# A graph attention layer: destination picks at full height with two key banks, and rows gathered earlier in the node and output stages

## The chip, the core and the metric

The kernel runs on one core of a Trainium2 chip. Its time is the device time of one launch in microseconds (us); a median of several runs is given, and one more execution is taken apart by the hardware profiler. The engines are PE (TensorE, the matrix engine), DVE (VectorE), ACT (ScalarE), POOL (GpSimd) and SP (SyncE, which here only starts transfers). Each has its own instruction stream, and semaphores tie the streams together. DMA transfers are started from the queues of SP, ACT and POOL.

## What is computed

A layer of a graph network: 12500 nodes with 128 features, 212500 edges sorted by their destination, 8 heads of 16 features. Cut to what matters:

```python
h = maximum(layernorm(x), 0)
q, v = h @ Wq.T + bq, h @ Wv.T + bv           # per node
k = edge_attr @ Wk.T + bk                     # per edge
qs, qd = q[src], q[dst]
in_m, out_m, diag_m = sum(qs*k), sum(qd*k), sum(qs*qd)   # per edge and head
score = (softmax_by_dst(in_m/4) + softmax_by_dst(out_m/4)
         + softmax_by_dst(diag_m/4)) * edge_weight ** lam
att = segment_sum(score * v[dst], dst)
out = x + leaky_relu(att @ Wo.T + bo, 0.1)
```

Since `v[dst]` is the same for all edges of a destination, the sum of the scores is taken per destination and head, and v is multiplied in afterwards.

## The kernel before

**Three stages** run one after the other, with a barrier between them. The *node stage* (`node_pass`) takes the nodes in 14 steps of 7 tiles of 128: layernorm, ReLU and one projection to q and v, which go to the tables `q_tab` and `v_tab` in memory. Besides, it prepares the edges: the destinations `dst_rows` are loaded with their predecessors, and from them come the marks where a segment begins, the powered edge weights (`pa_tab`) and, for each edge, how far its destination lies behind the first destination of its tile of 128 edges (`near_tab`, bf16). POOL makes the first casts and the differences for this, then gathers rows of destinations in nine batches of 11 indirect transfers (`batch`, L367), one row of 128 destinations on each partition; DVE counts in them how many stand at or below a node's number (`count`, L431 and L435), which tells where each node's last edge lies. The batches share a buffer of two, `rows_i`, so that batch m waits for count m-2.

The *edge stage* (`edge_pass`) is a loop over 104 units of four groups of four tiles of 128 edges, four units in each pass of a loop. For a unit SP's stream (`unit`, L681 to L700) requests, in this order, the source indices, the near values (broadcast over the partitions, two transfers of 64 partitions), the edge attributes (1 MB), sixteen windows of `q_tab` (64 KB each) and the weights `pa_sb`. Each buffer has a ring of four units (windows and gathered rows: eight groups), and each request waits until the old content has been used. POOL waits for the unit's indices and then issues sixteen indirect transfers (L728), each of which gathers 128 rows of q by source node.

For each group PE does five things: `keys` (L767) projects the edge attributes to k, with the weights as the stationary part; `pick` (L780) fetches q of each edge's destination out of the window, as a product of the window with a 0/1 matrix `onehot` which DVE has made (L941) by comparing near values with the partition's number; `turn` (L790) transposes the gathered source rows; `sums_of_heads` (L757) sums the products over the features of each head; `turn_sums` (L801) transposes results of the scans. A window of 128 rows lies on 64 partitions, two neighbouring rows to each, so that every run in memory is 1 KB. The pick of a tile is therefore made of two half-height matmuls which add up in `qd_ps`, and two tiles use the two halves of the partitions: eight matmuls in a group, and `qd_ps` takes two banks of the eight of PSUM. `k_ps` has one bank.

ACT copies k with its bias (L846) and the picked q (L852) to `kq`; DVE forms the product of k and q of the destination straight from `k_ps` (L951, it signals `kd_ready`) and the other two products at once (L955). Keys of group n wait for `kd_ready` n, which is the product of the group before; the pick waits for ACT's copy of the group before. The logits are scanned by segment on DVE, and the states go to the table `state`. PE's order in the loop is written by hand: pick, keys, sums of heads, turn, with the turned sums in between.

The *output stage* (`out_pass`) takes the nodes in 14 steps of 7 tiles again: DVE copies the step's positions of the last edges to `last_b` (`hand_over`, L1254), POOL gathers seven rows of `state` with them (L1199) into one of two buffers `st`, DVE makes the scores (`scores`: `rden`, `ratio`, and so on), multiplies v in, PE transposes and projects (L1209, L1216), and DVE finishes (`finish`, L1281 on). On DVE and POOL this is a loop over pairs of steps.

In names, `need(engine, sem, n)` is a wait that is left out where n is zero or below, and `RING` is eight groups. The trace shows two matmul instructions for each matmul written in float32, so a pick of eight matmuls stands there as x16.

## Time and profile before

| | |
|---|---|
| median of 3 runs (lowest, highest) | 3676.91 us (3676.63, 3685.78) |
| the profiled execution, and its span in the trace | 3703.28 us, 3701.5 us |
| node stage, edge stage, joining of the ends, output stage | 0 to 210, 211 to 3481, to 3511, 3512 to 3701.5 us |
| PE busy | 2073.6 us (56%) |
| POOL busy | 1801.2 us (49%) |
| DVE busy | 1746.9 us (47%) |
| ACT busy | 910.5 us (25%) |
| granted TensorE clock, mean | 0.755 of full speed |
| moved by DMA | 529.35 MB, 143 GB/s |

The busy time is that of compute instructions; instructions that wait, branch or start a transfer don't count, but for POOL's indirect gathers, whose work on POOL is a span of its own. Times in the rows are counted from the span's start. PEld is the load of weights into PE, which runs beside its matmuls. PEclk is the granted clock in shares of full speed: 1.00 is 2.4 GHz and 0.50 is 1.2 GHz.

### The profile page before, as it was taken

To read this page: it belongs to the slowest core of one execution; us is meant where nothing else is said; L and a number is where in the kernel's file an instruction comes from. 1 tells how busy PE (TensorE), PEld (TensorE's weight loads), DVE (VectorE), ACT (ScalarE), POOL (GpSimd) and SP (SyncE) were. 2 spreads that over 40 slices of the span, in tenths; PEclk is the share of its full clock that TensorE was granted. 3 is DMA by queue.
4 is the path that set the end of the run, shared out by engine and by line. 5 is a ranking of instruction groups with operands and counts; after the bars stand their busy time and mean duration, and the time that the engine had idled before them with its cause. 6 is when DMAs were issued, how large, how long until landed. Compare 5 with 4: busy or idle time off the path is not lost. (4 is left out here: it accounts for less than half of the span.)

```text
span 3701.5 us, 49521 instructions
## 1 busy us (share of the span) xinstructions
PE 2073.6 (56%) x14038; PEld 1133.3 (31%) x14038; DVE 1746.9 (47%) x2901; ACT 910.5 (25%) x1915; POOL 1801.2 (49%) x1874
## 2 busy tenths in 40 slices
PE   4434655566565556555655655665655656655434
PEld 3312332233332323232333323333332323323223
DVE  6533444444444444444444544454444544444445
ACT  3301222222222222222222222222222222222200
POOL 5555444454444445454444445454554444454154
PEclk8766777777777777777777777777777777777755
DMA  4555454454444455444444545454554544455134
GB/s 163 162 142 145 143 146 136 137 145 147 144 145 139 149 147 155 140 146 143 147 146 147 149 142 150 148 149 144 151 146 146 146 146 144 145 150 147 56 109 134
DMA packets 290944, 529.35 MB, mean 143 GB/s; under 512 B 82297, under 2 KB 196601, under 8 KB 277482
## 3 DMA queue, kind: packets, MB, share of 16 engines
q1 hardware_dynamic: 214186, 340.89, 31.2%
q0 software_dynamic: 59616, 119.35, 12.0%
q10 hardware_dynamic: 16992, 67.77, 4.8%
q14 instruction: 136, 1.11, 0.1%
q8 instruction: 14, 0.23, 0.0%
HBM read 442.73 MB, written 85.00 MB: 143 GB/s over the span
## 5 line engine op out<-in xcount | busy, mean ns | idle before, releaser
L728 POOL DMA_INDIRECT qsrc<-q_tab,idx_sb x1664 | 1589.1, 955 | 1647.6 <-DMA idx_sb<-in_idx 633.5
L951 DVE SCALAR_TENSOR_TENSOR prod<-k_ps,bk_col,kq 128x512 f32<-128x512 f32 x416 | 310.4, 746 | 1725.0 <-ACT kq L846 1061.4
L852 ACT COPY kq<-qd_ps 128x512 f32<-128x512 f32 x416 | 243.6, 586 | 2101.9 <-remote 1539.0
L767 PE MATMUL k_ps<-ea_sb,wk_sb 128*128 128x512 f32 x832 | 574.2, 778 | 305.1 <-DVE prod L951 199.0
L780 PE MATMUL qd_ps<-onehot,window 64*128 64x128 f32 x6656 | 576.3, 322 | 187.5 <-ACT kq L852 129.8
L801 PE MATMUL t_ps<-ident,sums 128*128 128x128 f32 x936 | 190.4, 319 | 845.1 <-ACT rows L875 727.2
L780 PEld LDWEIGHTS qd_ps<-onehot,window 64*128 64x128 f32 x6656 | 486.6, 221 | 280.7 <-issue 280.7
L955 DVE TENSOR_TENSOR prod<-qs_ps,kq 128x1024 f32<-128x1024 f32 x416 | 505.4, 1215 | 0.0
L757 PE MATMUL lg_ps<-prod,heads 128*32 128x384 f32 x3328 | 401.4, 558 | 1.5 <-DVE prod L955 1.5
L801 PEld LDWEIGHTS t_ps<-ident,sums 128*128 128x128 f32 x936 | 116.0, 157 | 903.2 <-ACT rows L875 723.8
L846 ACT ACTIVATE kq<-k_ps,bk_col 128x512 f32<-128x512 f32 x416 | 286.7, 689 | 313.6 <-PE k_ps L767 178.1
L790 PE MATMUL qs_ps<-ident,qsrc 128*128 128x128 f32 x1664 | 297.4, 298 | 66.8 <-issue 66.7
L941 DVE TENSOR_SCALAR_CACHE_REDUCE onehot<-near_sb,node_col 128x512 f32<-128x512 bf16 x416 | 306.2, 736 | 0.0
L790 PEld LDWEIGHTS qs_ps<-ident,qsrc 128*128 128x128 f32 x1664 | 186.5, 147 | 364.6 <-issue 364.6
L767 PEld LDWEIGHTS k_ps<-ea_sb,wk_sb 128*128 128x128 f32 x832 | 148.7, 224 | 374.8 <-DVE prod L951 200.9
L757 PEld LDWEIGHTS lg_ps<-prod,heads 128*32 128x32 f32 x3328 | 69.5, 115 | 396.8 <-issue 313.7
L986 DVE TENSOR_TENSOR_SCAN sums<-max_ps,terms 128x387 f32<-128x387 f32 x208 | 189.1, 951 | 3.6
L875 ACT COPY rows<-t_ps 128x384 f32<-128x384 f32 x312 | 148.8, 477 | 5.8 <-PE t_ps L801 5.8
L1199 POOL DMA_INDIRECT st<-state,last_b x98 | 95.4, 974 | 78.5 <-DVE last_b L1254 51.7
L367 POOL DMA_INDIRECT rows_i<-in_dst_rows,tile_i x99 | 99.5, 1005 | 68.5 <-issue 68.5
L966 DVE TENSOR_TENSOR_SCAN max_ps<-pa_sb,terms 128x387 f32<-128x387 f32 x104 | 100.9, 970 | 0.7 <-ACT terms L860 0.7
L339 PE MATMUL qv_ps<-wqv_sb,hT 128*128 128x256 f32 x196 | 65.4, 504 | 24.5 <-DVE vs L464 22.6
(148 smaller groups left out, 1055.9 us busy)
## 6 DMA issues: line engine op xcount, KB each, us to landing
ea_sb<-in_ea SPq DMA_DIRECT2D x104, 1024.0 KB
window<-q_tab SPq DMA_DIRECT2D x1664, 64.0 KB
state<-rows ACTq DMA_DIRECT2D x104, 576.0 KB
near_sb<-near_tab SPq DMA_DIRECT2D x208, 256.0 KB
pa_sb<-pa_tab SPq DMA_DIRECT2D x104, 258.0 KB, 3.4
qsrc<-q_tab,idx_sb POOLq DMA_INDIRECT x1664
xs<-in_x SPq DMA_DIRECT2D x28, 448.0 KB
q_tab<-qs SPq DMA_DIRECT2D x14, 448.0 KB
```

The source lines that it names most:

```text
L728: pool.indirect_dma_start(out=qsrc[:, r, j, :], out_offset=None, in_=q_tab, in_offset=bass.IndirectOffsetOnAxis(ap=idx_sb[:, q, g * GRP + ...
L757: t = nc.tensor.matmul(lg_ps[2 * SUP * j:2 * SUP * (j + 1), 0:A * P], heads[:, g, :], prod[:, m % 2, :, j * P:(j + 1) * P], start=g == 0, ...
L767: nc.tensor.matmul(k_ps[:, :], wk_sb[:, :], ea_sb[:, p, g * GRP * P:(g + 1) * GRP * P], start=True, stop=True).then_inc(k_ready, 1)
L780: t = nc.tensor.matmul(qd_ps[:, half, w_, :], window[k, r, w_, s, :], onehot[k, m % 2, at:at + P], start=s == 0, stop=s == SLOT - 1)
L790: t = nc.tensor.transpose(qs_ps[:, m % 2, j * P:(j + 1) * P], qsrc[:, r, j, :], ident[:, :])
L801: t = nc.tensor.transpose(t_ps[:, a * P:(a + 1) * P], sums[:, b, k, a, 1:W1], ident[:, :])
L846: nc.scalar.activation(kq[:, m % 2, 0, :], k_ps[:, :], ACT.Identity, bias=bk_col[:, 0:1]).then_inc(k_copied, 1)
L852: nc.scalar.copy(by_half(kq[:, m % 2, 1, :]), qd_ps[:, :, 0:WIDE, :]).then_inc(qd_copied, 1)
L941: nc.vector.tensor_scalar(onehot[:, m % 2, :].rearrange("p (w n) -> p w n", w=WIDE), near_sb[:, p, :, :].rearrange("p (w g) n -> p g w n", ...
L951: nc.vector.scalar_tensor_tensor(out=prod[:, g % 2, 2, :], in0=k_ps[:, :], scalar=bk_col[:, 0:1], in1=kq[:, g % 2, 1, :], op0=ALU.add, op1 ...
L955: nc.vector.tensor_tensor(prod[:, g % 2, 0:2, :], qs_ps[:, g % 2, :].unsqueeze(1).to_broadcast([P, 2, GRP * P]), kq[:, g % 2, :, :], ALU.m ...
L986: s = nc.vector.tensor_tensor_scan(sums[:, b, k, :, :].rearrange("p a i -> p (a i)"), max_ps[:, :, :].rearrange("p a i -> p (a i)"), terms ...
```

## The change

**Picks and keys.** A window lies on all 128 partitions, one row of 512 B on each; the pick of a tile is one matmul of full height, four in a group, and `qd_ps` takes one bank. The bank that becomes free is a second one for `k_ps`; keys of group n wait for the product of group n-2. Near values are plain distances (0 to 127), broadcast in one transfer of 128 partitions, and `near_tab` is written with 8 transfers instead of 16.

**Node stage.** POOL begins with its batches right after two memsets. The marks, and the near values, are made by DVE straight from integers (function `marks`, after the third pair of steps, ahead of count 1; before, DVE's part stood after the first pair). Nine constants are loaded from ACT's queue instead of SP's; SP loads the destinations between the first two loads of x. The indices of the first four units are loaded here, and the edge stage loads them no more. The last two counts stand at the beginning of the edge stage on DVE, before the positions of last edges are worked out; `count` with its buffers has moved to the enclosing function.

**Output stage.** POOL takes the positions directly from `last_i`, and `st` has four buffers (`RST`); batch k waits for the `ratio` of step k-4. `hand_over` is gone, and the loops on POOL and DVE are written out.

```diff
-SLOT = 2
-WIDE = GRP // SLOT
-KP = P // SLOT
+RST = 4
...
@@ node_pass, SP @@
             load(0, 0)
+            sp.dma_start(dst_i[:, 0, :], dst_rows.rearrange("(p c) i -> p (c i)", p=P)).then_inc(dst_in, 16)
             load(1, 1)
-            sp.dma_start(ident[:, :], env["ident_in"]).then_inc(consts, 16)
...
+            sp.dma_start(dst_i[:, 1, :], dst_prev).then_inc(prev_in, 16)
+            sp.dma_start(dist_sb[:, :], env["dist"]).then_inc(dist_in, 16)
             load(4, 0)
+            for q in range(QUAD):
+                sp.dma_start(idx_sb[:, q, :], idx[q]).then_inc(idx_in[q], 16)
...
         @block.scalar
         def _(act):
+            act.dma_start(ident[:, :], env["ident_in"]).then_inc(consts, 16)
...
@@ node_pass, POOL @@
-            nc.gpsimd.tensor_copy(dst_f[:, :], dst_i[:, 0, :]).then_inc(pool_step, 1)
-            nc.gpsimd.tensor_copy(prev_f[:, :], dst_i[:, 1, :]).then_inc(pool_made, 1)
...
-                nc.gpsimd.tensor_scalar(near[:, :, j, :], by_chunk(rel[:, :]), float(j), None, ALU.subtract).then_inc(near_ready, 1)
-            batch(0)
-            batch(1)
-            for m in range(2, NB):
+            for m in range(NB):
                 batch(m)
@@ node_pass, DVE @@
+            def marks():
+                nc.vector.tensor_tensor(same[:, :], dst_i[:, 0, :], dst_i[:, 1, :], ALU.is_equal).then_inc(step, 1)
...
+                nc.vector.tensor_tensor(near[:, :, :], by_chunk(dst_i[:, 0, :]),
+                                        dst_i[:, 0, ::P].unsqueeze(2).to_broadcast([P, NCH, P]), ALU.subtract
+                                        ).then_inc(near_ready, 1)
...
             for w in range(1, NSTEP // 2):
                 pair(w, min(2, 2 * (NSTEP // 2 - 1 - w) - 1))
-                count(w - 1)
+                if w == 2:
+                    marks()
+                count(dve, w - 1)
...
-            for m in range(NSTEP // 2 - 1, NB):
-                count(m)
+            count(dve, NB - 3)
@@ edge_pass, SP @@
-                need(sp, qs_turned, NG * (u - QUAD + 1))
-                sp.dma_start(idx_sb[:, q, :], idx[bass.ds(u, 1), :, :].rearrange("a p n -> (a p) n")
-                             ).then_inc(idx_in[q], 16)
+                if not isinstance(h, int) or h > 0:
+                    sp.wait_ge(qs_turned, NG * (u - QUAD + 1))
+                    sp.dma_start(idx_sb[:, q, :], idx[bass.ds(u, 1), :, :].rearrange("a p n -> (a p) n")
+                                 ).then_inc(idx_in[q], 16)
...
                     for j in range(GRP):
-                        half, w = j // WIDE, j % WIDE
-                        sp.dma_start(window[half * KP:(half + 1) * KP, r, w, :, :],
-                                     q_tab[bass.ds(base[j], P), :].rearrange("(p s) f -> p s f", s=SLOT)
-                                     ).then_inc(window_in[r], 16)
+                        sp.dma_start(window[:, r, j, :], q_tab[bass.ds(base[j], P), :]).then_inc(window_in[r], 16)
@@ edge_pass, PE @@
-                need(pe, kd_ready, n)
-                nc.tensor.matmul(k_ps[:, :], wk_sb[:, :], ea_sb[:, p, g * GRP * P:(g + 1) * GRP * P],
+                need(pe, kd_ready, n - 1)
+                nc.tensor.matmul(k_ps[:, m % 2, :], wk_sb[:, :], ea_sb[:, p, g * GRP * P:(g + 1) * GRP * P],
...
-                for w_, s in itertools.product(range(WIDE), range(SLOT)):
-                    for half in range(SLOT):
-                        k = slice(half * KP, (half + 1) * KP)
-                        at = (w_ * SLOT + s) * P
-                        t = nc.tensor.matmul(qd_ps[:, half, w_, :], window[k, r, w_, s, :],
-                                             onehot[k, m % 2, at:at + P], start=s == 0, stop=s == SLOT - 1)
+                for j in range(GRP):
+                    at = slice(j * P, (j + 1) * P)
+                    t = nc.tensor.matmul(qd_ps[:, at], window[:, r, j, :], onehot[:, m % 2, at], start=True, stop=True)
@@ edge_pass, DVE, before last_f @@
+            for m in range(NB - 2, NB):
+                count(dve, m)
@@ out_pass, POOL @@
-            with pool.Fori(0, NSTEP // 2) as w:
-                for b in range(2):
-                    pool.wait_ge(batch_ready, 2 * w + b + 1)
...
+            for k in range(NSTEP):
+                need(pool, step[1], k - RST + 1)
...
+                                            in_offset=bass.IndirectOffsetOnAxis(ap=last_i[:, at:at + 1], axis=0)
+                                            ).then_inc(st_in[k % RST], 16)
```

On PE, one group of the loop of the edge stage stands so before:

```order
L780 MATMUL qd_ps<-onehot,window 128x128 x8
L767 MATMUL k_ps<-ea_sb,wk_sb 128x512
L757 MATMUL lg_ps<-prod,heads 32x384 x4
L790 MATMUL qs_ps<-ident,qsrc 128x128 x4
L801 MATMUL t_ps<-ident,sums 128x128 x3
```

And so after:

```order
L768 MATMUL qd_ps<-onehot,window 128x128 x4
L757 MATMUL k_ps<-ea_sb,wk_sb 128x512
L747 MATMUL lg_ps<-prod,heads 32x384 x4
L777 MATMUL qs_ps<-ident,qsrc 128x128 x4
L788 MATMUL t_ps<-ident,sums 128x128 x3
```

No row has changed its place; four matmuls of the pick are gone from each group.

POOL opens the node stage before with its own casts and differences:

```order
L372 MEMSET pa 128x13
L373 MEMSET pa 128x13
L375 CAST dst_f<-dst_i 128x1664
L376 CAST prev_f<-dst_i 128x1664
L379 ISA
L379 TENSOR_TENSOR rel<-dst_f 128x1664
L385 TENSOR_SCALAR near<-rel 128x13x128 x2
L367 DMA rows_i<-in_dst_rows,tile_i 128x128 x99
```

And so after, between the branch that enters the stage and the one that leaves it:

```order
L374 UNCONDITIONAL_BRANCH
L386 MEMSET pa 128x13
L387 MEMSET pa 128x13
L381 DMA rows_i<-in_dst_rows,tile_i 128x128 x99
L135 UNCONDITIONAL_BRANCH
```

The gathers follow directly on the memsets.

In the output stage the body of POOL's loop is before (with its waits, and the branches around it):

```order
L1194 ISA
L1199 DMA st<-state,last_b 128x72 [waits batch_ready2]
L1199 DMA st<-state,last_b 128x72 x6
L1196 REGISTER_ALU
L1199 DMA st<-state,last_b 128x72 [waits batch_ready2]
L1199 DMA st<-state,last_b 128x72 x6
```

After, the stage begins on POOL with four batches that wait for nothing in the stage:

```order
L1187 DMA st<-state,last_i 128x72 x28
L1187 DMA st<-state,last_i 128x72 [waits node_step1]
L1187 DMA st<-state,last_i 128x72 x6
L1187 DMA st<-state,last_i 128x72 [waits node_step1]
L1187 DMA st<-state,last_i 128x72 x6
```

`node_step1` is the semaphore of DVE's `ratio`, so the fifth batch and those behind it follow DVE by four steps.

## Rows read from the trace of the kernel before

**Rows 1.** Busy time of the edge stage: us, PE, PEld, DVE, ACT, POOL, PEclk, DMA, GB/s.

```profile
330.00:3480.00 3150.00, 1866.42 (x13111) 975.84 (x13111) 1500.38 (x2340) 816.65 (x1731) 1526.96 (x1599) 0.77 0.49 145
```

**Rows 2.** Waits from 330 to 3480 us: sum in us, count, longest, by waiter and releaser.

```profile
ACT kq L852 <- remote: 1490.0, 121, 21.2
...
POOL qsrc L728 <- DMA idx_sb<-in_idx: 586.4, 73, 11.8
...
PE k_ps L767 <- DVE prod L951: 188.9, 97, 11.0
```

**Rows 3.** SyncE's requests for indices, timeline: start, duration of the issue, both in us.

```profile
1827.94 0.35 SPq L681 DMA_DIRECT2D idx_sb<-in_idx  x1
...
1858.27 0.37 SPq L681 DMA_DIRECT2D idx_sb<-in_idx  x1
```

**Rows 4.** Timeline of one unit: start us, busy us, [idle before, its releaser].

```profile
1848.48 0.58 ACT L852 COPY kq<-qd_ps 128x512 f32<-128x512 f32 x1 [12.04 <-remote]
...
1850.91 2.08 PE L780 MATMUL qd_ps<-onehot,window 64*128 64x128 f32 x16
...
1853.79 0.58 ACT L852 COPY kq<-qd_ps 128x512 f32<-128x512 f32 x1 [3.77 <-PE qd_ps L780]
...
1856.33 1.16 PE L780 MATMUL qd_ps<-onehot,window 64*128 64x128 f32 x16
...
1861.72 1.12 PE L767 MATMUL k_ps<-ea_sb,wk_sb 128*128 128x512 f32 x2 [0.39 <-DVE prod L951]
...
1862.36 0.94 POOL L728 DMA_INDIRECT qsrc<-q_tab,idx_sb  x1 [8.22 <-DMA idx_sb<-in_idx]
...
1876.08 0.94 POOL L728 DMA_INDIRECT qsrc<-q_tab,idx_sb  x1 [0.30 <-issue]
...
1879.94 0.58 ACT L852 COPY kq<-qd_ps 128x512 f32<-128x512 f32 x1 [15.28 <-remote]
```

**Rows 5.** Two stretches of 2 us in that unit, columns as in rows 1.

```profile
1850.00:1852.00 2.00, 1.92 (x13) 1.59 (x15) 2.00 (x3) 0.02 (x1) 1.39 (x3) 0.50 0.48 128
...
1858.00:1860.00 2.00, 2.00 (x17) 0.90 (x15) 1.97 (x5) 1.43 (x3) 0.00 (x0) 1.00 0.98 311
```

**Rows 6.** SyncE's issues: windows (min/median/max ns of an issue), then edge attributes (timeline).

```profile
L700 SPq DMA_DIRECT2D window<-q_tab x59: 3/469/1179, 1789.6 to 1899.3; - x59
...
1860.55 0.44 SPq L690 DMA_DIRECT2D ea_sb<-in_ea  x1
```

**Rows 7.** Output projection at a burst's start, timeline of weight loads and matmuls.

```profile
3534.12 3.06 PEld L1216 LDWEIGHTS z_ps<-wo_sb,hvT 128*128 128x128 f32 x14 [1.40 <-ACT hvT L1233]
...
3534.12 3.36 PE L1216 MATMUL z_ps<-wo_sb,hvT 128*128 128x128 f32 x14 [1.00 <-ACT hvT L1233]
```

**Rows 8.** DMA queue from 1811 to 1814 us: packets, MB, share of 16 engines.

```profile
q1 hardware_dynamic: 161, 0.13, 13.0%
```

**Rows 9.** Node stage, timeline of DVE and POOL.

```profile
14.52 0.21 DVE L425 CAST tile_i<-tile_f 128x99 int32<-128x99 f32 x1
...
34.51 1.15 POOL L367 DMA_INDIRECT rows_i<-in_dst_rows,tile_i  x1 [0.20 <-issue]
...
63.82 0.94 POOL L367 DMA_INDIRECT rows_i<-in_dst_rows,tile_i  x1 [0.30 <-issue]
...
67.03 0.69 DVE L464 TENSOR_TENSOR qs<-qv_ps,bqv_sb 128x512 f32<-128x512 f32 x1 [9.18 <-remote]
...
201.37 0.95 POOL L367 DMA_INDIRECT rows_i<-in_dst_rows,tile_i  x1 [0.30 <-issue]
...
205.51 1.62 DVE L435 TENSOR_REDUCE cnt<-le 128x11 f32<-128x1408 f32 x1
```

**Rows 10.** Output stage, timeline of POOL and DVE.

```profile
3517.99 0.97 POOL L1199 DMA_INDIRECT st<-state,last_b  x1 [14.78 <-DVE last_b L1254]
...
3562.11 0.94 POOL L1199 DMA_INDIRECT st<-state,last_b  x1 [0.30 <-issue]
...
3567.41 1.09 DVE L1281 TENSOR_TENSOR z<-z_ps,bo_sb 128x896 f32<-128x896 f32 x1 [15.08 <-remote]
```

More of the change, by code:

```diff
@@ L96, in gnn_kernel @@
         cnt = sb("cnt", [P, NN])
+        rows_i = sb("rows_i", [P, 2, LB * P], I32)
+        le = sb("le", [P, LB, P])
+        idx_sb = sb("idx_sb", [P, QUAD, SUP], I32)
+        idx_in = [sem(f"idx_in{q}") for q in range(QUAD)]
+        rows_in = [sem("rows_in0"), sem("rows_in1")]
+        rows_used = sem("rows_used")
+        le_ready = sem("le_ready")
         bases = sb("bases", [1, T], I32)
@@ L102, in gnn_kernel, with count @@
         cont_pen = sb("cont_pen", [P, 1])
+        def count(dve, m):
+            dve.wait_ge(rows_in[m % 2], 16 * LB * (m // 2 + 1))
+            need(dve, rows_used, m)
+            nc.vector.tensor_tensor(le[:, :, :], rows_i[:, m % 2, :].rearrange("p (l i) -> p l i", i=P),
+                                    nid[:, m * LB:(m + 1) * LB].unsqueeze(2).to_broadcast([P, LB, P]), ALU.is_le
+                                    ).then_inc(le_ready, 1)
+            dve.wait_ge(le_ready, m + 1)
+            nc.vector.tensor_reduce(cnt[:, m * LB:(m + 1) * LB], le[:, :, :], AX_X, ALU.add).then_inc(rows_used, 1)
         node_pass(nc, locals())
@@ L113, in node_pass @@
         "bases", "fix_i", "whole_pen", "cont_pen", "pa_tab"))
+    rows_i, rows_in, rows_used, idx, idx_sb, idx_in, count = (env[k] for k in (
+        "rows_i", "rows_in", "rows_used", "idx", "idx_sb", "idx_in", "count"))
     x_v, q_v, v_v, q_tab, dst_rows, dst_prev, dst_first, near_tab = (env[k] for k in (
         "x_v", "q_v", "v_v", "q_tab", "dst_rows", "dst_prev", "dst_first", "near_tab"))
-    NLOAD = 11
+    NLOAD = 9
     PARTS = (range(0, HALF // 2 + 1), range(HALF // 2 + 1, HALF))
@@ L161, in node_pass @@
         zeros = sb("zeros", [P, F])
-        rel = sb("rel", [P, T])
-        near = sb("near", [P, NCH, SLOT, P], BF16)
+        near = sb("near", [P, NCH, P], BF16)
         nfirst = sb("nfirst", [P, 4])
@@ L260, in _ @@
             sp.dma_start(q_tab[NPAD:NPAD + P, :], zeros[:, :]).then_inc(zeros_out, 16)
-            sp.wait_ge(near_ready, SLOT)
-            for a in range(NSUP * SLOT):
-                sp.dma_start(near_tab.rearrange("a c m s i -> a m c (s i)")[a],
-                             near[a * WIDE * NG:(a + 1) * WIDE * NG, :, :, :].rearrange("p c s i -> p c (s i)")
+            sp.wait_ge(near_ready, 1)
+            for a in range(NSUP):
+                sp.dma_start(near_tab.rearrange("a c m i -> a m c i")[a], near[a * SUP:(a + 1) * SUP, :, :]
                              ).then_inc(near_out, 16)
@@ L544, in edge_pass @@
         "bases", "last_i", "has", "fix_i", "whole_pen", "cont_pen"))
+    idx_sb, idx_in, count = (env[k] for k in ("idx_sb", "idx_in", "count"))
     q_tab, idx, ea, state, state_u, near_tab, pa_tab, dst_rows = (env[k] for k in (
@@ L576, in edge_pass @@
         ends_rows = sb("ends_rows", [P, 3, CH])
-        flat = window[0:CH, :, :, :, :].rearrange("p g j s f -> p (g j s f)")
+        flat = window[0:CH, :, :, :].rearrange("p g j f -> p (g j f)")
         def part_of(at, k, n):
@@ L600, in edge_pass @@
         t_ps = psum("t_ps", [P, 4 * P])
-        idx_in = [sem(f"idx_in{q}") for q in range(QUAD)]
         near_in = [sem(f"near_in{q}") for q in range(QUAD)]
@@ L666, in slot @@
             return (NG * q + m) % RING, (NG * q + m) // RING
-        def by_half(tile):
-            return tile.rearrange("p (h w i) -> p h w i", h=SLOT, w=WIDE)
         def scanned(h, q):
@@ L1162, in out_pass @@
         in_sem = [sem("in0"), sem("in1")]
-        batch_ready = sem("batch_ready2")
         pool_turns = sem("pool_turns2")
-        st_in = [sem("st_in0"), sem("st_in1")]
+        st_in = [sem(f"st_in{r}") for r in range(RST)]
         step = [sem(f"node_step{i}") for i in range(4)]
@@ L1290, in _ @@
             dve.wait_ge(wo_in, 32)
[L1291 to L1308 removed]
+            for k in range(NSTEP):
+                scores(k, k // 2, k % 2)
+                if k > 0:
+                    finish(k - 1, (k - 1) // 2, (k - 1) % 2)
             finish(NSTEP - 1, NSTEP // 2 - 1, 1)
```

206 lines of the change are left out of this document (80 added, 126 removed).

## The prediction

> **What bounds the kernel now.** I read the stages first: busy time by stretch [rows 1]. The edge stage, from 330 to 3480 us alone 3150 of 3701.5 us, decides; in it PE is busy 1866 us (59%), DVE 1500 (48%), POOL 1527 (48%), and the DMA engines 49%. No engine fills the stage, so the next view is who waits for whom there [rows 2]. ACT's copy of the picks (L852) waits 1490 us in 121 long waits, about one in each of the 104 units, and the releaser is given as remote, which names no cause; POOL waits 586 us for its indices. PE's own wait that the second key bank can remove, keys (L767) for DVE's first product (L951), is 189 us in 97 waits, and the longest of them, 11.0 us, belong to the same long stalls.
>
> The third view is time within one unit. SyncE (SP) asks for a unit's indices at 1827.94 and, 30.3 us later, for the next ones [rows 3]. Between two long waits of ACT, one unit falls into five pieces [rows 4]: the stall ends at 1848.48; the next pick is copied at 1853.79 (5.3 us); SP has then issued the last windows and asks for indices at 1858.27 (4.5 us); POOL's first gather starts at 1862.36 (4.1 us); the last gather of the twelve starts at 1876.08 (13.7 us, some 1.25 us each); ACT goes on at 1879.94 (3.9 us). Together 31.5 us. While POOL gathers without a break, the other engines get slower and stop, and they go on a few microseconds after its last gather. The same stands in the node stage (last gather of a run at 63.82, DVE at 67.03 after 9.18 us, [rows 9]) and in the output stage (3562.11, then 3567.41 after 15.08 us, [rows 10]), where there are no windows, no keys and no picks. So I take the stall as belonging to runs of gathers; what inside the chip makes it the rows don't show. After a stall PE runs at half its clock, and at full clock later [rows 5].
>
> **The pick.** Before, a group's pick is 16 matmul instructions of half height (eight matmuls, two passes each): 2.08 us at 1.2 GHz, 1.16 us at 2.4 GHz [rows 4]. After, it is 8 of full height, with the shape of the output projection, 14 of which take 3.36 us, their weight loads 3.06, at the start of a burst [rows 7]. Eight are then 1.75 to 1.92 us against 2.08: a gain of 0.16 to 0.33 us, not the half that the count suggests. At full clock no row has the shape; taken in the same ratio the gain is 0.1 to 0.2 us. Of the four picks of a unit one lies in the 5.3 us piece; the other three run in time that ends with the stall whatever they cost. I take 0.25 us per unit (all four would give 0.8).
>
> The trace shows why the halves were no loss: two half-height streams cost about as much per matmul pair as one full one. The Trainium skill, page "TensorE: Matmul & The Clock Gate", Part 3 on packing small matmuls, says that matmuls whose rows lie in different row groups run at the same time. The trace agrees to within those 0.16 to 0.33 us; by the rule alone the pick would gain nothing, and the sum below would be 26 us smaller.
>
> **The windows.** Each window becomes 128 runs of 512 B in place of 64 of 1 KB; bytes stay at 64 KB. SP's issue has a median of 0.469 us; one with 128 partitions takes 0.37 (indices) to 0.44 us (edge attributes) [rows 3, 6]. Four issues lie in the 4.5 us piece: 0.1 to 0.4 us, taken as 0.2. In a stretch with mostly windows a packet of SP's queue costs 13.0% of 16 engines over 3 us for 161 packets, 39 ns [rows 8]. 64 more packets for each window are between nothing (if a packet of half the size takes half the time) and 64 x 39 / 16 = 0.16 us of each DMA engine. Four windows stand in the queue ahead of the indices: 0 to +0.6 us in the 4.1 us piece, taken as 0, since the bytes are the same; sixteen a unit are up to +2.5 us of engine time. One broadcast of near values replaces two; it is issued behind the indices and hides there.
>
> **Two banks of keys.** PE's order of work stays; keys(n) wait for the products of n-2. In the undisturbed part the wait is small (0.39 us at 1861.72, [rows 4]); 188.9 us over 104 units would be 1.8 us per unit, an upper end that counts stalls which will only move to the next wait. Next late are PE itself (the pick starts right behind its predecessors) and ACT, whose keys copy still waits for the products two groups back. I take 0.3 us per unit, bounds 0 and 1.8.
>
> **The loop together.** 0.25 + 0.2 + 0.3 = 0.75 us of 31.5 per unit, 104 units: -78 us. The gathers (13.7 us) and the tail (3.9 us) are untouched: indices are preloaded for the first four units only, and later ones stand at the same place in SP's queue.
>
> **Node stage.** POOL loses its casts and the subtraction and may gather from 14.73 us (tile numbers ready) instead of 34.51: 19.8 us earlier [rows 9]. But only two batches fit the buffer, the third waits for a count on DVE, and the DVE work on destinations, with the near values that POOL made, now stands after the third pair of steps, ahead of count 1, so POOL's fourth batch starts no earlier than now. DVE is the engine behind which the takes of q and v are queued there, and PE, POOL and SP's stores wait for those. Two counts (of two instructions each, 1.62 us for the second [rows 9]) leave the stage, whose last gather starts at 201.37; they then stand before the first masks of the edge stage, where keys and windows are being loaded anyway. Nine constant loads on ACT's queue end before its first work. Bounds: -20 (the whole lead kept) to +5; taken -5.
>
> **Output stage.** POOL no longer waits for DVE's index copy (first gather at 3517.99) and may run up to four batches ahead. That saves some 6 us at the start, but the first run of gathers gets longer: now 36 gathers (to 3563), afterwards up to seven batches of 7 at 1.25 us, 61 us, before DVE's ratio holds POOL, if DVE is caught in the stall after its third. The stall then ends near 3577 in place of 3567.41: +10. Without a stall: -17 us. Later steps are paced by x and v loads that are not changed. Taken 0.
>
> **Sum.** -78 - 5 + 0 = -83 us on the profiled execution: 3703.28 (span 3701.5 plus 1.8 around it) becomes 3620. The median of the runs is 3676.91, 26 us below the profiled one; the same difference gives **3594 us**.
>
> **Rivals.** *Nothing moves* (same): the five pieces hold the unit, the pick gains nothing and keys were never late. For it: no piece but one has a pick in it, and 17.6 of 31.5 us are gathers and tail. 3670 us. *Twice the packets* (slower): windows are asked for while POOL gathers, and the landing of indices and gathers gets later. Place: the 4.1 and 3.9 us pieces. At half the engine time, 1.2 us a unit, it costs 125 us, at the full 2.5 us 260; it decides from 0.75 us a unit on. With the gains of PE off the path it ends at 3680 + 125 = 3800. For it: the DMA engines are 98% busy in a stretch shortly before the indices are asked for [rows 5]. Against it: windows are a whole ring of eight groups ahead, and the mean share is 49%. The Trainium skill, page "DMA: Bandwidth & Descriptors", section on bandwidth, calls transfers under 64 KB bound by descriptors, which would put the window near this rival; the 39 ns for a packet bears it out in part. *Fewer instructions* (faster): the stall comes once the engines have issued a certain amount, not at a time. Then the quarter fewer instructions of PE per group (16 of some 64) let more of the unit's work pass in the 6 us between first gather and stop: 1.6 us a unit more, 166 us, and 3594 - 166 = 3430 us. For it: the stall comes late in the stages with little PE work, 23 us after the first gather in the node stage (67.03 less 9.18, from 34.51, [rows 9]) and 34 us in the output stage (3567.41 less 15.08, from 3517.99, [rows 10]). Against it: nothing shows a count. *The early gathers do not start early* (the change fails to do what it says there) costs only the 5 us.
>
> **How the numbers follow.** Forecast 0.42, nothing moves 0.17, packets 0.28, fewer instructions 0.13. The forecast's own range is 3540 to 3650. For 8 in 10 the range reaches into both outer cases, 3460 to 3785, leaving about half of each out. About 0.3% (11 us) can be told from no change: faster 0.56 (forecast, fewer instructions, a little of the second), same 0.14, slower 0.30.
>
> **What would show it.** Right: picks of 8 at 1.75 to 1.92 us at half clock; indices asked for every 29.6 us or so; the wait of keys for L951 gone; runs of twelve gathers still followed by the stall. Wrong: picks of the old length; a longer tail behind the last gather or a unit above 31.5 us (packets); fewer or shorter long waits of ACT (instructions); a node stage that ends 10 us earlier or later.

## The result, and the profile after

The changed kernel takes 3307.45 us (median of 10 runs, 3265.66 to 3322.84), against 3688.12 us in runs of the same chips before: the ratio is **0.893 (95% interval 0.888 to 0.897)**. The ratio leaves out runs in a slower state, half of the changed kernel's; the two medians alone give 0.897. Forecast were 3594 us and a range of 3460 to 3785; the sign was right, the size was missed by far (83 us less were forecast, 381 measured). The profiled execution took 3316.58 us with a span of 3314.7. Cut at SyncE's first request for edge attributes, its last request for ends and the load of the output weights, it compares so (worked out from the two timelines):

| stage, us | before | after |
|---|---|---|
| node stage, up to the first edge attributes | 212.4 | 215.7 |
| edge stage | 3279.0 | 2880.4 |
| joining of the ends | 20.2 | 20.1 |
| output stage | 189.8 | 198.6 |

The edge stage gains 399 us, 3.8 us in each of 104 units; the other two stages lose 12. The window of the edge stage, columns as in [rows 1]:

```profile
330.00:3080.00 2750.00, 1698.02 (x9834) 962.41 (x9833) 1486.30 (x2328) 815.36 (x1724) 1521.41 (x1588) 0.80 0.53 164
```

PE runs a quarter fewer instructions there (9834 matmuls against 13111 in [rows 1]); DVE, ACT and POOL do what they did. Still no engine fills the stage. The waits of the same stretch (sum in us, count, longest), to be held against [rows 2]:

```profile
ACT kq L839 <- remote: 1276.2, 171, 19.4
...
POOL qsrc L718 <- DMA idx_sb<-in_idx: 463.8, 90, 10.5
```

PE's wait of keys for DVE's product, 188.9 us before, is gone from the page: keys now wait for edge attributes alone, 55.8 us.

```profile
L757 PE MATMUL k_ps<-ea_sb,wk_sb 128*128 128x512 f32 x832 | 525.6, 720 | 55.8 <-DMA ea_sb<-in_ea 55.8
```

All transfers, and SyncE's queue (packets, MB, share of 16 engines), on the page; the queue had 214186 packets for 340.89 MB before:

```profile
DMA packets 395658, 527.92 MB, mean 159 GB/s; under 512 B 82297, under 2 KB 301433, under 8 KB 382314
...
q1 hardware_dynamic: 317722, 339.94, 32.9%
```

The long waits are still there, once or more a unit, but shorter: 7.5 us on average (1276.2 / 171) against 12.3 in [rows 2]. One unit of the timeline, which answers to [rows 4]:

```profile
1802.37 0.31 SPq L676 DMA_DIRECT2D idx_sb<-in_idx  x1
...
1823.35 0.59 ACT L839 COPY kq<-qd_ps 128x512 f32<-128x512 f32 x1 [10.46 <-remote]
...
1824.17 2.07 PE L768 MATMUL qd_ps<-onehot,window 128*128 128x128 f32 x8 [1.40 <-ACT kq L839]
...
1826.42 0.76 SPq L676 DMA_DIRECT2D idx_sb<-in_idx  x1
...
1829.88 1.06 PE L768 MATMUL qd_ps<-onehot,window 128*128 128x128 f32 x8
...
1831.80 0.94 POOL L718 DMA_INDIRECT qsrc<-q_tab,idx_sb  x1 [3.13 <-DMA idx_sb<-in_idx]
...
1845.99 0.94 POOL L718 DMA_INDIRECT qsrc<-q_tab,idx_sb  x1 [0.30 <-issue]
...
1849.17 0.59 ACT L839 COPY kq<-qd_ps 128x512 f32<-128x512 f32 x1 [7.58 <-remote]
```

From the end of one stall (1823.35) to the request for indices (1826.42) it is 3.1 us, where [rows 4] and [rows 3] have 5.3 + 4.5 = 9.8. Request to first gather is 5.4 us (4.1 before), the twelve gathers 14.2 (13.7), the tail 3.2 (3.9). So one piece shrank: what SyncE and PE still have to do between the stall and the request. More of it is done **before** the stall. This unit is shorter than most; from the first gather of the 11th unit to that of the 99th, a unit takes 31.2 us before and 27.4 after. The mean over these units agrees with the reading: the step from a unit's last gather to the next unit's first falls from 9.2 to 6.0 us. The pick itself is 2.07 us at half clock and 1.06 at full clock in this unit, against 2.08 and 1.16 in [rows 4]. Over the 41st to the 396th pick, though, 2.07 us is the rarer length at half clock (29 picks); 75 take 1.91 or 1.92 us.

SyncE's issue of a window, over the loop (min/median/max ns), where [rows 6] had a median of 469:

```profile
L692 SPq DMA_DIRECT2D window<-q_tab x1565: 2/333/1486, 331.4 to 2999.9; - x196
```

The node stage, POOL and DVE, to be held against [rows 9]:

```profile
16.06 1.09 POOL L381 DMA_INDIRECT rows_i<-in_dst_rows,tile_i  x1 [15.17 <-DVE tile_i L425]
...
64.99 1.62 DVE L113 TENSOR_TENSOR le<-rows_i,nid 128x1408 f32<-128x1408 int32 x1
...
86.98 1.88 DVE L473 TENSOR_TENSOR same<-dst_i 128x1664 f32<-128x1664 int32 x1
...
99.80 1.62 DVE L113 TENSOR_TENSOR le<-rows_i,nid 128x1408 f32<-128x1408 int32 x1
...
188.17 1.63 DVE L113 TENSOR_TENSOR le<-rows_i,nid 128x1408 f32<-128x1408 int32 x1 [15.46 <-DMA rows_i<-in_dst_rows,tile_i]
```

The first gather starts 18.5 us earlier than the 34.51 us of before. Two batches later POOL depends on DVE's counts (`le` is the first of the two instructions of a count), the first at 64.99; the second stands behind the marks (`same`), at 99.80.

The output stage, DVE and POOL:

```profile
3116.94 0.97 POOL L1187 DMA_INDIRECT st<-state,last_i  x1 [9.19 <-POOLq L547]
...
3167.77 1.09 DVE L1258 TENSOR_TENSOR hv<-vs,score_m 128x896 f32<-128x896 f32 x1 [2.91 <-DMA vs<-v_tab]
...
3189.99 0.96 POOL L1187 DMA_INDIRECT st<-state,last_i  x1 [0.30 <-issue]
...
3195.90 1.09 DVE L1266 TENSOR_TENSOR z<-z_ps,bo_sb 128x896 f32<-128x896 f32 x1 [27.04 <-remote]
...
3201.55 0.95 POOL L1187 DMA_INDIRECT st<-state,last_i  x1 [10.60 <-DVE ratio L1247]
```

Gathers begin 0.8 us into the stage (6.3 before) and go on for 73 us, as far as the ring of four lets them. DVE stands still for 27 us and goes on 5.9 us after the last gather of the run; then POOL waits for DVE.

### The profile page after: what moved, and what is told of

It reads as the page before. It is cut to its first block and busy times, and to the rows that moved or that the text cites. A ratio compares the mean times of both kernels' runs of the same rounds, so it can differ in the third digit from the quotient of the medians.

```text
span 3314.7 us, 42376 instructions
## 1 busy us (share of the span) xinstructions
PE 1903.3 (57%) x10710; PEld 1120.6 (34%) x10710; DVE 1737.5 (52%) x2888; ACT 912.2 (28%) x1915; POOL 1796.8 (54%) x1869
## 2 busy tenths in 40 slices
DMA packets 395658, 527.92 MB, mean 159 GB/s; under 512 B 82297, under 2 KB 301433, under 8 KB 382314
## 3 DMA queue, kind: packets, MB, share of 16 engines
q1 hardware_dynamic: 317722, 339.94, 32.9%
q0 software_dynamic: 59616, 119.35, 13.3%
## 5 line engine op out<-in xcount | busy, mean ns | idle before, releaser
L768 PE MATMUL qd_ps<-onehot,window 128*128 128x128 f32 x3328 | 561.9, 324 | 257.9 <-issue 150.1
L768 PEld LDWEIGHTS qd_ps<-onehot,window 128*128 128x128 f32 x3328 | 513.2, 235 | 280.7 <-issue 280.3
L757 PE MATMUL k_ps<-ea_sb,wk_sb 128*128 128x512 f32 x832 | 525.6, 720 | 55.8 <-DMA ea_sb<-in_ea 55.8
L777 PE MATMUL qs_ps<-ident,qsrc 128*128 128x128 f32 x1664 | 289.6, 299 | 221.8 <-issue 124.1
L747 PE MATMUL lg_ps<-prod,heads 128*32 128x384 f32 x3328 | 383.8, 536 | 1.4 <-DVE prod L942 1.4
L757 PEld LDWEIGHTS k_ps<-ea_sb,wk_sb 128*128 128x128 f32 x832 | 158.1, 236 | 56.2 <-DMA ea_sb<-in_ea 56.2
L1187 POOL DMA_INDIRECT st<-state,last_i x98 | 102.4, 1045 | 54.2 <-issue 27.7
L353 PE MATMUL qv_ps<-wqv_sb,hT 128*128 128x256 f32 x196 | 60.9, 478 | 28.2 <-DVE vs L454 25.0
```

Of the source, the lines that this page charges most:

```text
L747: t = nc.tensor.matmul(lg_ps[2 * SUP * j:2 * SUP * (j + 1), 0:A * P], heads[:, g, :], prod[:, m % 2, :, j * P:(j + 1) * P], start=g == 0, ...
L757: nc.tensor.matmul(k_ps[:, m % 2, :], wk_sb[:, :], ea_sb[:, p, g * GRP * P:(g + 1) * GRP * P], start=True, stop=True).then_inc(k_ready, 1)
L768: t = nc.tensor.matmul(qd_ps[:, at], window[:, r, j, :], onehot[:, m % 2, at], start=True, stop=True)
L777: t = nc.tensor.transpose(qs_ps[:, m % 2, j * P:(j + 1) * P], qsrc[:, r, j, :], ident[:, :])
```

## The experiments

Ratios are against the kernel before, measured together with it on the same chip; "the change" stands at 0.893.

**Which edit of the loop.** Full height alone, in the kernel before:

```diff
-SLOT = 2
+SLOT = 1
```

> The kernel before with windows of 128 rows of 512 B, picks of four full-height matmuls and plain near values; one bank of keys, node and output stage as before. Theory hops (the second key bank is what pays: it takes DVE's first product and ACT's copy out of PE's path while both are slowed by the gathers): 3688 less 50 to 90, about 3620. Theory code (PE's loop before is too long and its code is loaded again in every pass, 136 packets of the instruction queue against 21 after; the shorter pick ends that): most of the 381 us, about 3370, with some 20 packets on that queue. The prediction's rival of twice the packets: slower than before, 3750 to 3800.

Ratio **0.901 (0.893 to 0.909)**: all of the gain, with one bank of keys (its edge stage takes 2875 us, that of the change 2880). Its page has as many packets of instruction loads as before, so these are not the cause:

```profile
span 3285.5 us, 42464 instructions
...
q14 instruction: 136, 1.11, 0.1%
```

The second bank alone (the running maximum gives up its bank):

```diff
-        max_ps = psum("max_ps", [P, A, W1])
+        max_ps = sb("max_ps", [P, A, W1])
-        k_ps = psum("k_ps", [P, GRP * P])
+        k_ps = psum("k_ps", [P, 2, GRP * P])
...
-                need(pe, kd_ready, n)
+                need(pe, kd_ready, n - 1)
...
```

> The kernel before with a second bank of keys and nothing else of the change; the bank is made free by keeping the running maximum in SBUF instead of PSUM, which leaves the work as it is. Theory hops: most of the gain, about 3400. Theory code: under 60 us, 3630 to 3690, since the loop's code is as long as before (about 136 packets on the instruction queue). The prediction's own price for the banks, 0.3 us in each of 104 units, gives 3657.

Ratio 0.988 (0.981 to 0.994). Both edits of the loop, without the other stages:

```diff
-SLOT = 2
+SLOT = 1
...
-                need(pe, kd_ready, n)
+                need(pe, kd_ready, n - 1)
...
```

> The kernel before with both edits of the edge loop (full-height picks and two banks of keys); node and output stage as before, indices of the first four units not loaded ahead. All theories: the edge stage holds the whole gain, so 3290 to 3320, and the same as the changed kernel within 15 us, the node and output stages of the changed kernel being worth 0 or a loss of 5 to 15 us.

Ratio 0.906 (0.898 to 0.913), no better than full height alone. The banks are worth 1.2% alone and nothing behind full height; theory "hops" falls.

**Code of PE's loop.** The changed kernel with a pass of eight units:

```diff
-            over_units(pe, unit)
...
+            with pe.Fori(0, NQUAD // 2 - 1) as w:
+                for b in range(2):
+                    for q in range(QUAD):
+                        unit(2 * w + 1 + b, q)
...
```

> The changed kernel with PE's loop written for eight units in a pass instead of four: the same instructions run in the same order, but the code of a pass is twice as long. Theory code: the instruction queue's packets come back (over 200) and with them much of the gain is lost, 3450 to 3650. Theory hops: loading is done ahead of need, 3300 to 3330.

Ratio 0.899 (0.893 to 0.905), unchanged, but the instruction packets stayed at 22, so the longer pass did not bring the loads back and the run says little. Full height with its 136 packets had already settled it. The Trainium skill, page "Runtime: NRT & Kernel Launch", section on instruction fetch mechanics, holds that fetching runs ahead and is mostly hidden, and that a taken branch out of what is loaded stalls. The first agrees with 0.901 at 136 packets and 0.893 at 21; a stall of the second kind does not show in the edge stages (2875 and 2880 us).

**Picks or windows.** Full height has two sides: fewer and larger instructions on PE, and windows over 128 partitions. The first attempt at PE's:

```diff
-                    t = nc.tensor.matmul(qd_ps[:, at], window[:, r, j, :], onehot[:, m % 2, at], start=True, stop=True)
+                    for c in range(2):
+                        at = slice(j * P + c * P // 2, j * P + (c + 1) * P // 2)
+                        t = nc.tensor.matmul(qd_ps[:, at], window[:, r, j, :], onehot[:, m % 2, at], start=True, stop=True)
```

> The changed kernel with each full-height pick cut into two matmuls of 64 columns: PE issues as many matmuls and weight loads for a group as before (16 and 16 in the trace), windows and transfers stay as changed. Full height alone gave a ratio of 0.901 to the kernel before, so either PE's instructions or the windows carry it. Theory instructions (what is slow while POOL gathers is each instruction that PE issues): the gain goes back, 3550 to 3680. Theory windows (64 KB over 128 partitions are issued by SyncE in 0.33 us against 0.47, and SyncE's windows stand ahead of the next indices): no change, 3280 to 3330.

Ratio 0.976 (0.968 to 0.983). But each pick also takes 1.90 us at full clock instead of 1.06, so number and duration rise together. The next run puts back the very instructions of the kernel before, on full-height windows:

```diff
-                for w_, s in itertools.product(range(WIDE), range(SLOT)):
-                    for half in range(SLOT):
-                        k = slice(half * KP, (half + 1) * KP)
+                for w_, s in itertools.product(range(2), range(2)):
+                    for half in range(2):
+                        k = slice(half * P // 2, (half + 1) * P // 2)
...
```

> The kernel of full height alone (one bank of keys, ratio 0.901) with the pick's matmuls as they were before: sixteen of half height for a group in the trace, two row halves beside each other, on windows that still come as 128 rows of 512 B. The halves of different tiles are added up, so the picked values are meaningless; number, shape and order of the instructions are those of the kernel before. Theory of SyncE's issues (a window over 128 partitions is issued in 0.33 us, over 64 in 0.47): the gain stays but for 4 x 0.1 us of pick in a unit, 3300 to 3345. Theory of PE's instructions: the gain goes, 3600 to 3690.

Ratio **0.946 (0.936 to 0.956)**, between both theories. The pick lasts 1.16 us at full clock and SyncE issues a window in 0.333 us:

```profile
1810.58 1.16 PE L780 MATMUL qd_ps<-onehot,window 64*128 64x128 f32 x16
...
L700 SPq DMA_DIRECT2D window<-q_tab x1443: 2/333/1458, 329.9 to 2996.1; - x181
```

So nearly half of the gain goes with PE's instructions, though the picks last only 4 x 0.1 us longer in a unit: it is their number. And split_pick, with the same number and picks 0.74 us longer at full clock, some 3 us or more in a unit, has units only 0.6 us longer (30.2 against 29.6; 1.1 by the ratios): duration counts for less. The Trainium skill, page "TensorE: Matmul & The Clock Gate", Part 3 on packing, says that matmuls of different row groups run together; the picks' durations agree (1.16 against 1.06 us), and the price of the halves stands elsewhere.

**The other half.** Twice as many issues for the same windows:

```diff
-                        sp.dma_start(window[:, r, j, :], q_tab[bass.ds(base[j], P), :]).then_inc(window_in[r], 16)
+                        for c in range(2):
+                            k = slice(c * P // 2, (c + 1) * P // 2)
+                            sp.dma_start(window[k, r, j, :], q_tab[bass.ds(base[j] + c * P // 2, P // 2), :]
+                                         ).then_inc(window_in[r], 16)
...
```

> The changed kernel with each window asked for in two transfers of 64 partitions, 64 rows of 512 B each: the same bytes and runs, the same picks, but 32 issues of SyncE in a unit instead of 16. Theory windows: SyncE's time per unit rises by 16 x 0.33 us = 5.3 us or more and the next indices come as much later, 3600 to 3900. Theory instructions: 3280 to 3340, since PE's work is the same.

Ratio 1.260 (1.252 to 1.268), 4666 us: units of 40.7 us, far more than expected. Issues over 64 partitions take 0.47 us again, also with 512 B runs: 32 x 0.469 - 16 x 0.333 = 9.7 us of the 13.3 that a unit is longer. POOL waits for its indices:

```profile
L694 SPq DMA_DIRECT2D window<-q_tab x2907: 1/469/1440, 329.9 to 3999.2; - x194
...
1835.85 0.94 POOL L721 DMA_INDIRECT qsrc<-q_tab,idx_sb  x1 [22.23 <-DMA idx_sb<-in_idx]
```

An attempt to slow SyncE without transfers:

```diff
-                    need(sp, qd_ready, NG * u + g - RING + 1)
                     for j in range(GRP):
+                        need(sp, qd_ready, NG * u + g - RING + 1)
```

> The changed kernel with the wait for a group's old windows repeated ahead of each of its four windows, where it has been met already: twelve more short instructions of SyncE in a unit, some 0.1 us each where nothing slows them and 0.7 us where gathers do, and no more transfers. Theory of SyncE's issues: 1.2 to 4 us a unit more, 3430 to 3700. If not SyncE's time but the number of transfers or of partitions decides: 3290 to 3330.

Ratio 0.892 (0.886 to 0.897), but the trace has as many instructions of SyncE in a unit as without the edit (73): the repeated waits rode on instructions that stood there already. The run tells nothing. Half of each window left out does:

```diff
-                        sp.dma_start(window[:, r, j, :], q_tab[bass.ds(base[j], P), :]).then_inc(window_in[r], 16)
+                        sp.dma_start(window[0:P // 2, r, j, :], q_tab[bass.ds(base[j], P // 2), :]).then_inc(window_in[r], 16)
...
-                    t = nc.tensor.matmul(qd_ps[:, at], window[:, r, j, :], onehot[:, m % 2, at], start=True, stop=True)
+                    t = nc.tensor.matmul(qd_ps[:, at], window[0:P // 2, r, j, :], onehot[0:P // 2, m % 2, at], start=True, stop=True)
```

> The changed kernel with half of each window left out: 64 rows of 512 B over 64 partitions, sixteen issues of SyncE in a unit as now, half the bytes and packets; the pick multiplies these 64 rows alone. What remains of the gain once PE's instructions are put back (half_pick against the kernel before) is 1.6 us a unit. If the longer issue over 64 partitions (0.47 against 0.33 us) is what that is: 3307 + 104 x 1.6 = 3470. If packets or bytes: 3200 to 3307.

Ratio **0.952 (0.944 to 0.960)**, 3483 us: with half the bytes in a window and 1000 packets fewer a unit (2512 against 3535) the kernel is slower by 176 us (some 217 by the ratios), near the 3470 us of the longer issue. The pick over 64 rows is longer too, by 0.1 us (1.16 at full clock), which by split_pick is worth little.

```profile
L692 SPq DMA_DIRECT2D window<-q_tab x1464: 2/469/1536, 330.2 to 2997.4; - x183
```

**Instructions of which engine.** Sixteen increments for each group, in PE's stream and then in DVE's:

```diff
...
                         pick(h, q, g + 1)
+                        for _ in range(16):
+                            pe.sem_inc(pads, 1)
                         keys(h, q, g + 1)
```

> The changed kernel with sixteen semaphore increments that nobody waits for in PE's stream for each group (64 a unit, as many instructions as the pick of half height has over that of full height). Theory of the number of instructions (from the first gather of a run to the stop, all engines together issue about 150 instructions, 145 to 163 in every kernel so far, so that each further one is left for after the stop): as much as the half-height picks cost, 2.3 us a unit, 3500 to 3570. If it is matmuls and weight loads that count, or PE's time: 64 x 0.05 = 3.2 us of PE's sequencer at the most, with the stop unchanged: 3310 to 3400.

```diff
...
                         pick_mask(h, q, g + 2)
+                    for _ in range(16):
+                        dve.sem_inc(pads, 1)
```

> The changed kernel with the same 64 increments a unit in DVE's stream, sixteen behind each group's mask. If instructions of all engines count together: 3500 to 3570, like those in PE's stream. If only PE's count: 3310 to 3350, since DVE is busy half of the time.

Ratios 0.928 (0.920 to 0.937) and 0.922 (0.914 to 0.930): both cost, 130 and 105 us by the ratios (1.25 and 1.0 us a unit; 0.8 and 0.4 in the one traced execution of each), and both less than expected. At 3404 and 3357 us they lie between the numbers of the two theories, nearer to those of the rivals (up to 3400 and 3350) than to the 3500 to 3570 of the number of instructions; so that theory's price did not hold. On DVE, an engine with time to spare, they cost nearly what they cost on PE. I counted, for units 11 to 98 of each trace, what starts between the first gather of a unit and the last PE instruction ahead of PE's longest gap (of at least 2 us); PE's are matmuls and weight loads, without the increments:

| kernel | unit, us | instructions a unit | until the stop: us | all engines | PE's |
|---|---|---|---|---|---|
| before | 31.2 | 452 | 6.9 | 150 | 95 |
| banks_only | 30.5 | 452 | 6.4 | 145 | 89 |
| split_pick | 30.2 | 448 | 7.7 | 146 | 94 |
| half_pick | 29.6 | 449 | 6.8 | 153 | 95 |
| full_height | 27.3 | 384 | 7.7 | 147 | 84 |
| after | 27.4 | 384 | 7.5 | 149 | 84 |
| pe_pads | 28.2 | 448 | 8.6 | 164 | 81 |
| dve_pads | 27.8 | 448 | 6.5 | 142 | 68 |
| window32 | 29.1 | 384 | 7.4 | 139 | 80 |

On average all engines together start 139 to 164 instructions and then stop; PE's share falls from 84 to 68 when DVE gets more of them, but stays at 81 when PE gets them. These are means. Counted in the same way within the run of twelve gathers, the number in a single unit spreads by a standard deviation of 23 to 41, about 15 to 29% of the mean, and the time by 1.8 to 2.7 us, 26 to 38%. Kernels outside the table differ: 167 in edge_only and long_code, 117 after 5.2 us in half_gathers. So the number is steadier than the time, but it is not fixed.

**The gathers, and a faster version.** Half of them left out:

```diff
-                    for j in range(GRP):
+                    for j in range(GRP // 2):
                         pool.indirect_dma_start(
...
```

> The changed kernel gathering two of each group's four tiles of source rows and using them twice: half of POOL's gathers are left out (8 of 16 in a unit, 10 us in place of 20). Theory of the prediction, that the stall belongs to long runs of gathers: runs of six are over before the others stop, the long waits of ACT go, and a unit falls to 16 to 18 us, some 2200 us in all. If the stall is no matter of the gathers: 3000 to 3300.

Ratio 0.691 (0.686 to 0.697), 2559 us, units of 20.3 us: neither number. ACT's waits shrink but do not go:

```profile
ACT kq L839 <- remote: 567.9, 96, 7.5
```

Indices asked for a unit earlier (`ahead` is the next unit):

```diff
...
-                    sp.wait_ge(qs_turned, NG * (u - QUAD + 1))
-                    sp.dma_start(idx_sb[:, q, :], idx[bass.ds(u, 1), :, :].rearrange("a p n -> (a p) n")
-                                 ).then_inc(idx_in[q], 16)
+                    sp.wait_ge(qs_turned, NG * (u + 1 - QUAD + 1))
+                    sp.dma_start(idx_sb[:, ahead[1], :], idx[bass.ds(u + 1, 1), :, :].rearrange("a p n -> (a p) n")
+                                 ).then_inc(idx_in[ahead[1]], 16)
```

> The changed kernel with a unit's indices asked for at the start of the unit before it on SyncE, ahead of that unit's sixteen windows. POOL then no longer waits for SyncE (mean step to the first gather of a unit 6.1 us now), only for the turns of eight groups earlier. Theory windows: SyncE's chain is off POOL's path, 3050 to 3200. If the stall goes with unbroken runs of gathers, it gets shorter as runs of four replace runs of twelve, and the time falls below 3000. Theory instructions: PE is as slow as before, 3250 or more.

Ratio 0.848 (0.843 to 0.853), 3136 us: 1.9 us less a unit, within the number for the windows (3050 to 3200), and not below 3000 as shorter runs of gathers would have it. With near values and weights issued by ACT besides:

```diff
+                    if g == 2 and exists(h, q, 2 * NG):
+                        fetch(h + (q + 2) // QUAD, (q + 2) % QUAD)
...
```

> Indices asked for a unit earlier (3136 us), and besides near values and weights asked for from ACT's queue instead of SyncE's: some 1.4 us of issues and waits a unit less on SyncE, 0.8 us more on ACT. If SyncE's time still enters the unit in full: 104 x 1.4 = 145 us less, about 2990. If with early indices POOL and PE set the unit: 3100 to 3150.

Ratio 0.841 (0.836 to 0.846), 3123 us: 13 us less, not the 145 of SyncE's time. Early indices on the loop as changed, with the other stages as before:

```diff
-                need(sp, qs_turned, NG * (u - QUAD + 1))
...
+                    need(sp, qs_turned, NG * (u + 1 - QUAD + 1))
...
```

> Both edits of the edge loop with early indices, node and output stage as before the change. The trace of the changed kernel has 3 us more up to the edge stage and 9 us more in the output stage than before: 10 to 25 us less than the changed kernel with early indices (3136), 3110 to 3126. If the new node and output stages gain: 3140 or more.

Ratio 0.837 (0.832 to 0.842), 3112 us. And this with ACT's share of the issues:

```diff
+            def fetch(h, q):
+                u = QUAD * h + q
+                need(act, onehot_ready, NG * (u - QUAD + 1))
...
```

> The edge loop as changed with early indices, node and output stage as before the change (3112), and near values and weights asked for from ACT's queue: 13 us less, as with the changed kernel, so about 3098.

Ratio **0.820 (0.814 to 0.826)**, 2996 us, the fastest, 8% under the change (0.820 / 0.893); it gained more than the 13 us foreseen, 1.0 us a unit between the traces (25.5 against 24.5), and why stays open.

```profile
span 3008.7 us, 42610 instructions
```

## Why the prediction was wrong

*What bounds the kernel.* Right in kind: no engine, but a unit made of gathers, a stall and the work left behind it. Without half of its gathers the changed kernel takes 0.774 of its time (0.691 / 0.893).

*"Of the four picks of a unit one lies in the 5.3 us piece; the other three run in time that ends with the stall whatever they cost."* This step failed, and with it the forecast: the picks that were put at nothing do pay. The pick's duration was sized well: 0.1 us less at full clock, and 0.17 less in most picks at half clock (1.91 against 2.08), with 0.01 in the unit shown. The number of its matmuls was what paid: putting the sixteen half-height matmuls back costs 4.4 points of the ratio, 163 us or 1.6 us in each unit (2.3 between the two traces), where 0.25 was taken for the pick and all four by their duration would give 0.8. How it pays is argued only: if the engines start some number of instructions after the first gather and then stop, as the means of the table have it, each one that is saved lets later work move ahead of the stall. The rival *fewer instructions* named this mechanism, priced it at 1.6 us and got a chance of 0.13, with a time of 3430 us, since the windows were missing in it; "nothing shows a count" was an argument from a view I had not made. The table's first row could have been made from the trace before, though one row does not tell a number from a time. That its price of 1.6 us came out is in part luck, since the increments, priced by the same mechanism, cost about half of what was expected.

*The windows.* "Four issues lie in the 4.5 us piece: 0.1 to 0.4 us, taken as 0.2" failed twice. The price of an issue over 128 partitions was read off two rows of other transfers, 0.37 and 0.44 us; it is 0.333, so each window saves 0.136 us. The edge attributes, the same transfer in both kernels, show that such a price moves: their issue has a median of 0.441 us before and 0.333 after. And all sixteen count, not four: 16 x 0.136 = 2.2 us, of which the step from the kernel before to half_pick shows 1.9 a unit (5.4 points; 1.6 between the traces), one issue of near values less included. The rival of *twice the packets* fell: packets rose from 290944 to 395658 while SyncE's queue took 32.9% of the engines (31.2% before), and cutting bytes and packets in window32 without cutting issues made it slower. The Trainium skill, page "DMA: Bandwidth & Descriptors", section on bandwidth, calls transfers under 64 KB bound by descriptors; here the runs show SyncE's issue as the cost, and no run shows a cost of the number of runs.

*Two banks:* taken 0.3 us a unit within 0 and 1.8; 0.6 alone, nothing behind full height. The wait for L951 is gone, as forecast, and PE is simply late elsewhere.

*"The gathers and the tail are untouched":* the gathers are; the step from a unit's twelfth gather to its thirteenth falls from 4.1 to 3.5 us on average (also in banks_only alone); that PE has its turn done earlier is my guess.

*Sum of the loop:* 0.75 us forecast, 3.8 measured: 1.6 to 1.9 for the windows, 1.6 to 2.3 for PE's instructions, nothing for the banks.

*Node and output stage.* -5 and 0 were taken; the trace has +3 and +9. The node stage is 213 to 221 us in the eleven kernels that have the new one and 205 to 215 in the seven with the old one, some 8 us more on average: the lead of 18.5 us did not shorten the stage, and the sign was wrong. The output stage is 198 to 202 us in the ten other kernels that have the new one and 184 to 191 in the seven with the old one, the kernel before included, so the loss of some 11 us is real. The prediction had a mechanism for it ("+10"), and the rows above fit it: with a ring of four the first run of gathers gets long, DVE is caught in it, and POOL then waits for DVE. I had set it against a gain that the paced steps behind it could not use. With early indices, the kernel with the old stages is 24 us faster than that with the new ones (3112 against 3136).

*Still open:* what makes the engines stop, and whether it is a number of instructions at all. An increment on PE or DVE costs less than a matmul or a weight load does by half_pick (1.25 and 1.0 us against 1.6 for 64 a unit, by the ratios). That the time until the stop also varies little (6.4 to 8.6 us) leaves room for another reading; against it stands that DVE's extra increments bring the stop a microsecond earlier instead of adding to the count. But PE's extra increments do add to it (164) and bring the stop a microsecond later, at nearly the same place of PE's work (81 instructions against 84), which speaks for a place in the program. Other stages speak against a fixed time and against a fixed number: all engines but POOL first pause for 3 us or more 14.0 us after the first gather in the node stage of the changed kernel, with 181 instructions started, and 40.5 us after it in the output stage of the kernel before, with 185; in the changed kernel's output stage two runs of 15 and 17 gathers have such a pause after 70 and 58.

## What to carry to other kernels

Where all engines stop together while POOL gathers, do not price an edit by the piece of the unit in which it stands alone: here the matmuls of all four picks and all sixteen issues of a unit counted, where the forecast had taken one pick and four issues. Count the instructions of all engines between the first gather and the stop, unit by unit and with their spread, before work outside the critical piece is put at nothing. Give the price of a transfer's issue a range, as the same transfer was issued in 0.441 us in one kernel and in 0.333 in another; and ask for what a slow producer needs ahead of bulk that can wait.

## What the runs showed that was not expected

SyncE issues a window over 128 partitions faster than one over 64: 0.333 against 0.469 us, the latter for runs of 512 B and of 1 KB alike, and halving a window's bytes this way made the kernel 176 us slower. Sixteen half-height matmuls that take 0.1 us longer than eight full ones still cost 1.6 us a unit more. And the output stage whose gathers start 5.5 us earlier takes 9 us longer in the trace, some 11 on average over all kernels.
